# Weight products in three column passes, in one program with layers 0 and 1

### Which function is being tuned?

```python
def _L0_cond_ref(x, language_ids, W, Wr, A, B):        # 8 experts, rank 16, top 2
    base = jnp.einsum('btd,od->bto', x, W)
    logits = jnp.einsum('btd,ed->bte', x, Wr)
    ...
    h = jnp.einsum('btd,erd->bter', x, A)
    lora_out = jnp.einsum('bter,bte,eor->bto', h, gates, B)
    return base + SCALING * lora_out

def _L1_cond_ref(x, adapter_mapping, W, b, lora_As, lora_Bs):   # 32 adapters, rank 16
    base_out = jnp.einsum('bti,oi->bto', x, W) + b
    lora_h = jnp.einsum('bti,bir->btr', x, lora_As[adapter_mapping])
    lora_out = jnp.einsum('btr,bro->bto', lora_h, lora_Bs[adapter_mapping])
    return base_out + lora_out * SCALING
...
x = x + _L0_cond_ref(...)      # x is (128, 64, 1024), float32
x = x + _L1_cond_ref(...)
x = x + _L2_cond_ref(...)      # one of 8 matrices (1024, 1024) per batch
x = x + _L3_cond_ref(...)      # a long convolution over the 1024 columns
```

### What was edited?

The products phase is gone as a phase of its own; its work is in the block of layers 0 and 1. The 27 blocks now go in three passes of nine row blocks, each against 512 columns (24 matmuls): first the adapter columns, then the two halves of I + W1. The weight blocks are loaded and split again in each pass, in three buffers. The results of the last two passes are split from PSUM into the tile loop's operand directly, with no store and reload. `pa` is still stored and reloaded, after the first pass. The table steps on VectorE are spread over the blocks 2 to 17. The first tile's input is split in blocks 18 to 21, and its low-rank matmuls come between the blocks 22 to 26 of the last pass. The tile loop's own work is as before.

```diff
-def products_phase(nc, keep, across, io):
...
+PASSES = 3
+ROWS = KB + 1
+BLOCKS = PASSES * ROWS
+AHEAD = 22
+
+
+def layers01_phase(nc, keep, across, io):
...
+        q_parts = [m_parts[0], m_parts[1], x_parts[1]]
+        q_raw = [m_raw[0], m_raw[1], x_raw[1]]
...
+        p_block = p_out[1:4]
+        p_cum = p_h1
+        p_row = p_gt
...
+                def load_s(g):
+
+                    if g > 2:
+                        sp.wait_ge(block_done, g - 2)
+                    sp.dma_start(s_raw[g % 3][:], io["s0"][g % ROWS]).then_inc(s_loaded[g % 3], 16)
+
+                def load_q(r):
+
+                    if r > 3:
+                        sp.wait_ge(q_ready, KB + r - 3)
+                    half, j = r // KB, r % KB
+                    sp.dma_start(q_raw[1 + half][:, j, :], io["w1t"][j, :, half * HALF:(half + 1) * HALF]
+                                 ).then_inc(qw_loaded[r % 4], 16)
+
...
+                for g in range(1, BLOCKS - 3):
+                    load_s(g + 3)
+                    if g + 3 < 2 * KB:
+                        load_q(g + 3)
+                    if g == 9:
+                        sp.wait_ge(block_taken, ROWS)
+                        sp.dma_start(io["pa"].rearrange("s p (k r) -> p s k r", r=RANK), pa[:]).then_inc(a_stored, 16)
+                    if g == 11:
+                        sp.wait_ge(a_stored, 16)
+                        for half in range(2):
+                            sp.dma_start(by_token_raw[:, half, :, 1, PW:PW + FW], io["fixed"]
+                                         ).then_inc(fixed_loaded, 16)
+                    if g == 12:
+                        sp.wait_ge(adapter_ready, 1)
+                        slots = adapters_of(0)
+                        for b in range(TB):
+                            sp.dma_start(first_pa_raw[b // 4][:, b % 4, :],
+                                         io["pa"][bass.ds(slots[b], 1)].rearrange("a p c -> p (a c)")
+                                         ).then_inc(pa_loaded, 16)
+                    if 13 <= g < 13 + XC:
+                        c = g - 13
+                        sp.dma_start(raw_chunk(0, c), io["xt"][0, :, c * XK:(c + 1) * XK, :]).then_inc(x_loaded[c], 16)
+
+
+                sp.wait_ge(pa_ready, 9)
+                load_b(0, slots)
+
+                sp.wait_ge(block_done, BLOCKS)
+                sp.wait_ge(tables_done, 1)
...
+                def diag_s(g):
+
+                    m = g % ROWS
+                    if m < KB:
+                        pool.wait_ge(s_loaded[g % 3], 16 * (g // 3 + 1))
+                        blk = s_raw[g % 3][:, m, :]
+                        pool.tensor_tensor(blk, blk, ident[:], ALU.add).then_inc(s_diag, 1)
+
+                def diag_q(r):
+
+                    if on_diagonal(r):
+                        pool.wait_ge(qw_loaded[r % 4], 16 * (r // 4 + 1))
+                        col = r % KB % (KB // 2) * P
+                        blk = q_raw[1 + r // KB][:, r % KB, col:col + P]
+                        pool.tensor_tensor(blk, blk, ident[:], ALU.add).then_inc(q_diag, 1)
+
...
-                split_pa(0, first=True)
+                for g in range(BLOCKS - 2):
+                    diag_s(g + 2)
+                    if g < 2 * KB:
+                        diag_q(g)
+                    if g == 0:
+                        wide_constants()
+                    if g == 17:
+                        split_pa(0, first=True)
+                pool.wait_ge(block_done, BLOCKS)
...
+                def s_hi(g):
+                    m = g % ROWS
+                    if m < KB:
+                        act.wait_ge(s_diag, g // ROWS * KB + m + 1)
+                    else:
+                        act.wait_ge(s_loaded[g % 3], 16 * (g // 3 + 1))
+
+                    if g > 2:
+                        act.wait_ge(block_done, g - 2)
+                    act.copy(s_parts[g % 3][0][:], s_raw[g % 3][:]).then_inc(s_hi_ready, 1)
+
+                def q_hi(r):
+                    if on_diagonal(r):
+                        act.wait_ge(q_diag, r + 1 if r < KB else r + 1 - KB)
+                    else:
+                        act.wait_ge(qw_loaded[r % 4], 16 * (r // 4 + 1))
+                    act.copy(q_parts[1 + r // KB][0][:, r % KB, :], q_raw[1 + r // KB][:, r % KB, :]
+                             ).then_inc(q_hi_ready, 1)
+
+                def m_hi(g):
+
+                    act.wait_ge(block_done, g + 1)
+                    act.copy(m_parts[g // ROWS - 1][0][:, g % ROWS, :], p_block[g % 3][:]).then_inc(m_hi_ready, 1)
+
...
+                for g in range(BLOCKS):
+                    if g + 2 < BLOCKS:
+                        s_hi(g + 2)
+                    if g < 2 * KB:
+                        q_hi(g)
+                    if g == 6:
+                        act.wait_ge(tables_loaded, 16 * TABLES)
+                        act.wait_ge(consts_ready, 1)
+                        act.activation(sk[:, AR, :], lar[:], ACT.Exp, bias=keep["zero"][:]).then_inc(decay_rates, 1)
+                    if g == 9:
+                        act.wait_ge(angles_ready, 1)
+                        zero = keep["zero"][:]
+                        act.activation(sk[:, MAG, :], co[:, DRE, :], ACT.Exp, bias=zero).then_inc(sines_ready, 1)
+                        act.activation(sk[:, SI, :], co[:, UF, :], ACT.Sin, bias=zero, scale=TWO_PI
+                                       ).then_inc(sines_ready, 1)
+                        act.activation(sk[:, SH, :], co[:, UF, :], ACT.Sin, bias=zero, scale=TWO_PI / 2
+                                       ).then_inc(sines_ready, 1)
+                    if g == 16:
+                        act.wait_ge(fixed_loaded, 32)
+                        act.copy(fixed[:, :, 0], fixed_raw).then_inc(fixed_hi_ready, 1)
+                    if g == 18:
+                        act.wait_ge(tables_done, 1)
+                        act.wait_ge(zeros_stored, 16)
+                    if 18 <= g < 18 + XC:
+                        x_hi(0, 0, [g - 18])
+                    if g == AHEAD + 1:
+                        gate_exp(0)
+                    if g >= ROWS:
+                        m_hi(g)
+                    if g == AHEAD:
+                        tokens_lo(0)
...
+                def s_lo(g):
+                    dve.wait_ge(s_hi_ready, g + 1)
+                    dve.tensor_tensor(s_parts[g % 3][1][:], s_raw[g % 3][:], s_parts[g % 3][0][:], ALU.subtract
+                                      ).then_inc(s_ready, 1)
+
+                def q_lo(r):
+                    dve.wait_ge(q_hi_ready, KB + r + 1)
+                    part = 1 + r // KB
+                    hi, lo = q_parts[part]
+                    dve.tensor_tensor(lo[:, r % KB, :], q_raw[part][:, r % KB, :], hi[:, r % KB, :], ALU.subtract
+                                      ).then_inc(q_ready, 1)
+
+                def take_a(g):
+                    dve.wait_ge(block_done, g + 1)
+                    dve.tensor_copy(pa[:, :, g, :], p_block[g % 3][:].rearrange("p (s r) -> p s r", r=RANK)
+                                    ).then_inc(block_taken, 1)
+
+                def m_lo(g):
+                    dve.wait_ge(m_hi_ready, g + 1 - ROWS)
+                    hi, lo = m_parts[g // ROWS - 1]
+                    dve.tensor_tensor(lo[:, g % ROWS, :], p_block[g % 3][:], hi[:, g % ROWS, :], ALU.subtract
+                                      ).then_inc(block_taken, 1)
+
...
+                between = {2: batch_experts, 3: gate_biases, 4: rates, 5: batch_places, 6: rates_middle, 7: rates_end,
+                           8: angles, 9: slot_tables, 10: exp_minus_one, 11: exp_minus_one_middle,
+                           12: exp_minus_one_end, 13: cosines, 14: state_coefficients, 15: state_coefficients_end,
+                           16: slot_ranks, 17: slot_experts}
...
                 dve.sem_inc(b_ready, 2)
-
-                dve.memset(ranks1_by_token[:], 0.0).then_inc(zeros_ready, 1)
-                x_lo(0, 0)
-                dve.wait_ge(fixed_hi_ready, 1)
-                dve.tensor_tensor(fixed[:, :, 1], fixed_raw, fixed[:, :, 0], ALU.subtract).then_inc(fixed_ready, 1)
-                dve.wait_ge(zeros_ready, 1)
-                take_tokens(0, first=True)
-                gates(0)
-                m_lo_parts([KB])
-                gated(0, 0)
+                s_lo(0)
+                for j in range(KB):
+                    dve.wait_ge(q_hi_ready, j + 1)
+                    dve.tensor_tensor(q_parts[0][1][:, j, :], q_raw[0][:, j, :], q_parts[0][0][:, j, :], ALU.subtract
+                                      ).then_inc(q_ready, 1)
+                s_lo(1)
+                for g in range(BLOCKS):
+                    if g + 2 < BLOCKS:
+                        s_lo(g + 2)
+                    if g < 2 * KB:
+                        q_lo(g)
+                    if g == 2:
+                        dve.wait_ge(tables_loaded, 16 * TABLES)
+                        dve.wait_ge(consts_ready, 1)
```

(229 more changed lines are left out.)

741 lines of the change are left out of this document (265 added, 476 removed).

### What does the profiler show before the change?

One profiled execution on the slowest core, in us unless ns is written; L12 is line 12 of the kernel. 1 busy time (PEld: TensorE's weight loads), 2 busy tenths in 40 slices (PEclk: granted clock), 3 DMA queues, 4 the chain that ended last, 5 costly groups with the idle time before them and its releaser, 6 DMA issues. The chain is left out here.

```text
span 2418.6 us, 40494 instructions
## 1 busy us (share of the span) xinstructions
PE 2339.0 (97%) x12514; PEld 2029.6 (84%) x12515; DVE 904.8 (37%) x1771; ACT 591.6 (24%) x839; POOL 646.6 (27%) x567
## 2 busy tenths in 40 slices
PE   8967999999999999999979999999999979999999
PEld 6856888888888888888868888888888869999998
DVE  4335333333333333333121121221111137777776
ACT  3113222222222222221221111111111124444443
POOL 2003111111111111111043050414100036666665
PEclk9988999999999999999989999999999989999999
DMA  4234332232233333333344353444333357777775
GB/s 179 95 103 145 89 82 79 78 88 66 70 85 85 87 84 88 84 88 85 109 126 149 91 173 91 135 130 130 95 95 100 91 164 260 257 258 255 260 261 185
DMA packets 255898, 313.02 MB, mean 129 GB/s; under 512 B 153908, under 2 KB 177013, under 8 KB 255861
## 3 DMA queue, kind: packets, MB, share of 16 engines
q1 hardware_dynamic: 96196, 189.38, 24.6%
q10 hardware_dynamic: 154032, 105.93, 15.4%
q0 software_dynamic: 5632, 17.24, 2.1%
HBM read 203.72 MB, written 108.76 MB: 129 GB/s over the span
## 5 line engine op out<-in xcount | busy, mean ns | idle before, releaser
L1416 PE MATMUL p_x<-w_hi,x_hi 128*128 x1040 | 405.4, 390 | 13.5 <-DVE x_lo L1369 13.5
L1417 PE MATMUL p_x<-w_lo,x_hi 128*128 x1040 | 405.3, 390 | 0.0
L1418 PE MATMUL p_x<-w_hi,x_lo 128*128 x1040 | 405.1, 390 | 0.0
L1094 PE MATMUL p_out<-x_hi,m_hi 128*128 128x512 f32 x1024 | 404.9, 395 | 0.0
L1096 PE MATMUL p_out<-x_hi,m_lo 128*128 128x512 f32 x1024 | 400.0, 391 | 0.0
L1095 PE MATMUL p_out<-x_lo,m_hi 128*128 128x512 f32 x1024 | 399.7, 390 | 0.0
L1416 PEld LDWEIGHTS p_x<-w_hi,x_hi 128*128 128x128 f32 x1040 | 195.7, 188 | 54.3 <-issue 13.6
L1418 PEld LDWEIGHTS p_x<-w_hi,x_lo 128*128 128x128 f32 x1040 | 195.7, 188 | 40.6
L1417 PEld LDWEIGHTS p_x<-w_lo,x_hi 128*128 128x128 f32 x1040 | 195.7, 188 | 40.6
L1096 PEld LDWEIGHTS p_out<-x_hi,m_lo 128*128 128x128 f32 x1024 | 192.6, 188 | 41.4
L1094 PEld LDWEIGHTS p_out<-x_hi,m_hi 128*128 128x128 f32 x1024 | 193.1, 189 | 37.4
(11 more groups left out here) (296 smaller groups left out, 3852.2 us busy)
## 6 DMA issues: line engine op xcount, KB each, us to landing
x_dram<-x_out ACTq DMA_DIRECT2D x258, 256.0 KB, 3.1
x_raw<-x_dram SPq DMA_DIRECT2D x132, 256.0 KB, 2.8
x_raw<-xt_dram SPq DMA_DIRECT2D x64, 512.0 KB, 6.2
x_sb<-x_dram SPq DMA_DIRECT2D x64, 512.0 KB, 5.1
out_dram<-out_sb ACTq DMA_DIRECT2D x64, 512.0 KB, 2.8
t_raw<-kpad_dram SPq DMA_DIRECT2D x64, 384.0 KB, 3.7
t_raw<-kpad_dram SPq DMA_DIRECT2D x64, 320.0 KB, 4.5
w_raw<-w2t_dram POOLq DMA_DIRECT2D x32, 512.0 KB, 4.0
```

The source lines that it names most:

```text
L1094: pe.matmul(out, w_hi, v_hi, start=start, stop=False)
L1416: pe.matmul(out, x_hi[:, k, :], hi, start=(k == 0), stop=False)
L1417: pe.matmul(out, x_hi[:, k, :], lo, start=False, stop=False)
L1418: last = pe.matmul(out, x_lo[:, k, :], hi, start=False, stop=(k == KB - 1))
```

### What were the times without the change?

| what | value |
|---|---|
| time, median of 3 | 2420.01 us (2419.51 to 2420.13) |
| time of the profiled execution | 2420.05 us |
| its span | 2418.6 us |
| TensorE busy | 2339.0 us, 97% |
| VectorE, ScalarE, GpSimd busy | 904.8, 591.6, 646.6 us |
| matmuls of the products phase | x648, 62.2 + 61.3 + 61.3 us (each counted with its overlap) |
| TensorE busy from 163 to 183 us | 0.00 us |
| first tile's low-rank matmuls | begin at 183.80 us; a pair starts every 0.27 us at full clock |
| adapter store (2 MB), issue to landing | 11.8 us |
| a weight block (512 KB), issue to landing | 3.3 us |
| memory moved | 313.02 MB |

### Faster or slower?

Run time went down by 1.3%.

The changed kernel takes 2389.29 us (median of 4 runs, 2387.38 to 2390.25) against 2420.07 us before (2419.51 to 2421.84): a ratio of 0.987, interval [0.9857, 0.9882], or 30.8 us less. The profiled execution took 2390.16 us, its span is 2388.6 us.

What follows compares the result with a forecast made beforehand. TensorE was taken to set the time where the change acts. Gains from start, hidden low-rank work and clock come to 42.4 us, less 3 us for late blocks: 2420 - 39 = 2381 us, between 2374 and 2391.

Steps and rivals of the forecast that it cites:

- The start: Kernel start: 512 instead of 1536 columns to copy and subtract before the first matmul, 11.6 to about 8.3 us.
- The idle stretch: Before the first main product: waits of 21.1 and 7.7 us hidden under blocks; inserted low-rank matmuls cost about 10.6 us.
- The half clock: First tile's main product: its first nine matmuls no longer run at 0.43 us each, which adds 1.9 us.
- The term for late blocks: Product blocks: 3 us set against the gain for blocks that come late, from the adapter store and dense VectorE blocks.
- two dense VectorE blocks: VectorE among the product blocks: 13 small steps, and a large subtraction, beside its 1.23 us weight-block subtraction; within the 3 us.
- The adapter store: Queue that the weight blocks use: the store takes some 12 us there; within the 3 us for late blocks.
- The sum: Start to first main product: 42.4 us gained together, less 3 us for late blocks, leaves 39 us.
- The way to a slower kernel: All 27 blocks 2 us late by VectorE's chain: 54 us lost against 42 gained, 2432 us; chance of slower 0.02.

### Why was the prediction right, and where it was 8 us off?

The main cause of the gain: before the change TensorE had 47.8 us between its last product matmul (162.7 us) and the first tile's main product (210.51 us), 33.1 us of it in four waits and most of it at half clock. The change moves the work of this stretch among the product blocks. After it, the main product starts at 177.45 us. Put back step by step, and each time compared with the kernel before on the same chip, the gain of 30.8 us comes in three parts. With the first tile's low-rank part put behind the blocks the gain was 22.4 us (2396.79 us), 8.4 us less. With the store and reload of the adapter product put there too it was 9.7 us (2409.43 us), another 12.6 us less. These remaining 9.7 us are, by the traces, the earlier start (8.1 instead of 11.6 us), which was foreseen, 1.6 us less of the wait for the adapter columns, and about 5 us by the dropped reload of the main product, whose size was not foreseen and which no run shows alone.

**The start.** Forecast: 8.3 us instead of 11.6, since only 512 columns must be split before the first matmul. Measured: 7.97 us, 8.0 to 8.2 us in the other runs. Right.

**The idle stretch.** Forecast: the waits of 21.1 and 7.7 us lie under the blocks, and the low-rank matmuls cost about 10.6 us of TensorE between them. Right: none of these waits is left, and the low-rank matmuls took 10.6 us. With the two late spots mended (the subtraction of the first tile's fixed columns moved three blocks later on VectorE, the second tile's adapter rows loaded earlier) the main product started at 172.37 us, with 2.6 us of waits before blocks still in it; without those it is 169.8 us, where the forecast had 170. That it is this close is partly luck: in that trace the matmuls at the start came up to full clock at 11.6 us, 2.5 us earlier than in the changed kernel's, which is worth about 1.2 us.

**The half clock.** The granted clock was 0.50 (1.2 GHz) from 208 to 213 us before the change, after waits of 7.7 and 1.5 us, and the first nine matmuls of the main product started 0.43 us apart instead of 0.23. Forecast: 1.9 us for that; they run at full clock now. Right: from the start of the main product to the end the kernel took 2208.1 us before, and 2206.1 and 2206.7 us in the two runs with the second tile's adapter rows loaded earlier. The Trainium skill says in TensorE: Matmul & The Clock Gate, in the part on the HAM clock gate, that the chip sets the clock by how busy TensorE has been of late, with half of 2.4 GHz as the idle state; the trace agrees: before the change the clock was 1.00 from 188 to 193 us, where TensorE worked without a wait, and 0.50 from 198 to 208 us, around the wait of 7.7 us.

**The term for late blocks was too small.** Forecast: 3 us. Measured: 5.2 us of waits, and 7.5 us in the start of the main product (177.45 instead of 170). Of the difference, 1.4 us is the half clock behind the longest wait, 3.9 us (0.50 from 127 to about 130 us); the other 0.9 us lies elsewhere, in part in the start, which ran at half clock until 14.1 us and not to the same time in every run. The forecast gave the half clock behind a late block no term. It named two dense VectorE blocks, one of 13 small steps and one with a large subtraction, but both loads fell in one block (with 14 steps), and its length was not added up: 5.9 us of table steps and 2.4 us of subtraction are 8.4 us, and with the two splits that VectorE makes for every block 10.1 us, where a block is 5.4 us. Two of the steps also grew, to 1.25 and 1.15 us beside GpSimd's splits of the adapter columns, from 0.71 us each where GpSimd was idle. With the subtraction moved three blocks later the wait fell to 1.7 us; the kernel took 2385.35 us, and the main product started 4.5 us earlier, of which 3.6 us are the wait and its half clock. With the adapter product's store, reload and splits and this subtraction put behind all blocks, none was late. The adapter store also came as feared, with little effect: the weight block issued at 72.49 us, 4.6 us behind the store (11.9 us to landing), was with GpSimd at 81.29 us, 8.8 us after its issue, and TensorE waited 0.9 us for it. With the store put behind the blocks, the same weight block was there 3.7 us after its issue. The Trainium skill says in DMA: Bandwidth & Descriptors, under queues, rings and completion order, that each DMA engine takes a ring's descriptors in their order; the trace agrees, with 8.8 us behind the store and 3.7 us without it.

**The second tile was missed altogether.** The forecast took the tile loop as unchanged and gave it no loss. The loop is unchanged, but its loads are issued from a fixed place, the end of the blocks, and the loop now begins under a microsecond behind it instead of far behind. Before, the second tile's input was issued at 195.91 us, 14.6 us ahead of the main product; after, at 182.33 us, 4.9 us behind it. Between the last block and this load lie 5.4 us in which the queue only reads the tile's eight adapter numbers. So its adapter rows were split at 204.0 us and TensorE wanted them at 201.7. The wait is only 2.4 us, but the clock was 0.53 from 205 to 208 us, and the second tile's low-rank part took 12.8 us instead of 8.5. From the start of the main product to the end the kernel took 2211.2 us, and 2206.1 us with these rows loaded earlier. So 4 to 5 us of the gain went this way, a loss that the gain itself had made.

**The sum.** The forecast's 42.4 us without losses, less 7.5 us for late blocks (forecast 3) and about 5 us in the second tile (forecast 0), is 29.9 us; the two profiled executions differ by 30.0 us, the medians by 30.8. With both spots mended the kernel took 2381.11 us, where 2381 was forecast; about 1 us of this agreement is the luck of the start. So the mechanism holds and the gains were sized rightly, and what missed was the size of one loss and the presence of another.

**What the forecast gave no price of its own** is the dropped split of the reloaded main product. Before, VectorE's subtractions for it (1.2 us each, one per row block) stood between the steps of the low-rank part, two of them (3.7 us) right before the first step of the gates. It was folded into the hidden waits, so the sum did not suffer; but even with the low-rank part and the adapter product's store and reload behind the blocks, TensorE's wait for the gates was 4.7 us instead of 7.7 and the one for the token ranks 0.9 instead of 2.8. That the dropped split is the cause is read from the timelines; no run puts it back alone.

**The way to a slower kernel,** every one of 27 blocks 2 us late by VectorE's chain, did not come: 3 blocks were late, 5.2 us together. VectorE's steps made one of them late, 3.9 us; the other two, 0.9 and 0.4 us, were short of a weight block that had been loaded late. That the three weight buffers gave VectorE the slack for the rest is likely, but was not tested.

### What carries over to other kernels?

When serial steps of a helper engine are spread over blocks of the main engine, add up each block's steps with what the engine must do anyway, and compare with the block's length: one block over it costs what its length is over (10.1 us beside 5.4 us made a wait of 3.9 us) and then the half clock behind the wait. Add them up by the length that they have beside the other engines' new work, not by the old one. When a phase is moved earlier, look at what is issued from a fixed place for the phase after it: its lead shrinks by what was gained (from 14.6 us ahead to 4.9 us behind). A low average load of the helper (39% here) says nothing of either.

### What did the runs show that was not expected?

- A short wait cost more than its length, by the half clock behind it. The wait of 2.4 us in the second tile made its low-rank part 4.2 us longer (12.76 instead of 8.53 us). Behind a late block (3.7 to 4.0 us of wait) the granted clock was 0.50 for 3.4 us in the two traces of the changed kernel, which cost 1.4 us, and for 6.8 us in the run with the second tile's rows loaded earlier, which cost 2.8 us. Behind waits of 0.4 to 1.7 us before blocks it stayed at 1.00.
- At the start of the kernel, too, the end of the half clock differs from execution to execution: 14.1 and 13.9 us in the changed kernel, 12.2 us with the subtraction moved, 11.6 us with both spots mended, with the first matmul at 8.0 to 8.2 us each time. That is up to 1.2 us of time that no edit made.
- VectorE and GpSimd slowed each other. A table step on 544 elements took VectorE 0.71 us with GpSimd idle and 1.25 us beside GpSimd's split, about as long as a 128x1024 subtraction (1.22 us); a pair of 128x256 splits on GpSimd took 2.89 us at that time and an equal pair 1.44 us just ahead of it.
- The waits in a chain can shrink when other work is taken off the engine that walks it, without anything in the chain changing: 7.7 to 4.7 us for the gates, with the splits of the reloaded product gone from VectorE.
